# A Mamba block kernel: four row products move from GpSimd to ScalarE, and the exponents' matmuls come one unit later

## The diff under test

- ScalarE makes RH for chunks 3 to 7, head by head (four operations of 128x128 with a scale for each partition), before it takes the exponential of the chunk two before; GpSimd still makes RH of chunks 0 to 2 and RL of all.
- TensorE's exponents come one unit later: chunk 1 after unit 14 (was 13), chunks 2 to 7 within and after units 15 to 17 (were 14 to 16).
- Units 12 and 13 of z go through silu before the first exponential.
- GpSimd's split of the fourth weight block comes after the rows of chunk 0, no longer ahead of `aL`.

```diff
-        AFTER = {11: 0, 13: 1, 14: 3, 15: 5, 16: 7}
-        MIDWAY = {14: 2, 15: 4, 16: 6}
+        AFTER = {11: 0, 14: 1, 15: 3, 16: 5, 17: 7}
+        MIDWAY = {15: 2, 16: 4, 17: 6}
+        EARLY_Z = 2
+        R_POOL = 3
...
+        def r_free(engine, c):
+
+            if c >= 2:
+                engine.wait_ge(lt_ps, c - 1)
+                if n_carried(c - 1):
+                    engine.wait_ge(ec_ps, n_carried(c - 1))
...
             def r_of(c):
 
-                if c >= 2:
-                    pool.wait_ge(lt_ps, c - 1)
-                    if n_carried(c - 1):
-                        pool.wait_ge(ec_ps, n_carried(c - 1))
-                pool.tensor_tensor(RH[:, c % 2], over_heads(U[:, :]), heads(f(aH[:, c, :])), ALU.mult
-                                   ).then_inc(r_made, 1)
+                r_free(pool, c)
+                if c < R_POOL:
+                    pool.tensor_tensor(RH[:, c % 2], over_heads(U[:, :]), heads(f(aH[:, c, :])), ALU.mult
+                                       ).then_inc(rh_made, 1)
                 pool.tensor_tensor(RL[:, c % 2], over_heads(U[:, :]), heads(f(aL[:, c, :])), ALU.mult
-                                   ).then_inc(r_made, 1)
+                                   ).then_inc(rl_made, 1)
...
             step(a[:, :, :], dt[:, :, :], expA[:, :].unsqueeze(1).broadcast_to([P, TILES, HEADS]), ALU.mult)
-            split_w(3)
-
             pool.wait_ge(a_hi, 1)
...
             for c in range(TILES):
+                if c == 1:
+                    split_w(3)
                 if c == 3:
                     split_w(4)
                 r_of(c)
...
+            def rows_of_a(c):
+
+                r_free(act, c)
+                for h in range(HEADS):
+                    ins = act.activation(RH[:, c % 2, h, :], U[:, :], ACT.Copy, scale=f(aH[:, c, h:h + 1]))
+                ins.then_inc(rh_scaled, 1)
+
+            for u in range(CONV_UNITS, CONV_UNITS + EARLY_Z):
+                z_silu(u)
             act.wait_ge(sp, 1)
+            act.wait_ge(a_hi, 1)
             for c in range(TILES):
+                if R_POOL <= c + 2 < TILES:
+                    rows_of_a(c + 2)
                 decays(c)
                 if c in (1, 2):
                     wo_hi_of(c - 1)
-            for u in range(CONV_UNITS, IN_UNITS):
+            for u in range(CONV_UNITS + EARLY_Z, IN_UNITS):
                 z_silu(u)
...
             def exponents(c):
 
-                pe.wait_ge(r_made, 2 * (c + 1))
+                if c < R_POOL:
+                    pe.wait_ge(rh_made, c + 1)
+                else:
+                    pe.wait_ge(rh_scaled, c - R_POOL + 1)
+                pe.wait_ge(rl_made, c + 1)
```

More of the change, by code:

```diff
@@ L219, in build @@
         dtT_ps, dtT_in = sem("dtT_ps"), sem("dtT_in")
-        r_made, lt_ps, ec_ps, xb_ps, cb_ps = (sem(n) for n in ("r_made", "lt_ps", "ec_ps", "xb_ps", "cb_ps"))
+        rh_made, rh_scaled, rl_made = sem("rh_made"), sem("rh_scaled"), sem("rl_made")
+        lt_ps, ec_ps, xb_ps, cb_ps = (sem(n) for n in ("lt_ps", "ec_ps", "xb_ps", "cb_ps"))
         lt_masked = sem("lt_masked")
@@ L778, in _, with z_silu @@
             conv_silu(CONV_UNITS - 1)
+            def z_silu(u):
+                b, hf, g = in_unit(u)
+                act.wait_ge(proj, u + 1)
+                act.activation(ZT[:, 2 * (b - 3) + g, half(hf)], ps[u % 6][:, :], ACT.Silu).then_inc(z_act, 1)
             def decays(c):
@@ L787, in decays @@
                                    ).then_inc(ec_exp, 1)
[L789 to L792, removed]
             def rows_xb(c):
```

## The computation

```python
def mamba2(x, w_in, conv_w, conv_b, A_log, D, dt_bias, w_out):
    zxbcdt = x @ w_in.T
    z, xs, Bs, Cs, dt = jnp.split(zxbcdt, ...)
    xBC = silu(causal_conv(concat(xs, Bs, Cs)) + conv_b)
    dt = softplus(dt + dt_bias)
    a = (dt * -exp(A_log))            # (B, c, H, Q) with Q = 128
    cs = cumsum(a, -1)
    Ldec = where(tri, exp(cs[..., :, None] - cs[..., None, :]), 0.0)
    att = einsum('bchqn,bchkn->bchqk', Cc, Bc) * Ldec
    Yd = einsum('bchqk,bchkp->bchqp', att, Xdt)
    ...                               # states, Yo = C . prev . exp(cs)
    return ((Yd + Yo) + D * xs) * silu(z) @ w_out.T
```

## The kernel as it stood

| what | before |
|---|---|
| median of three runs | 475.82 us |
| profiled execution: own time, span | 476.0 us, 474.3 us |
| TensorE busy (share of the span) | 458.6 us (97%) |
| GpSimd, VectorE, ScalarE busy | 249.9, 322.9, 190.1 us |
| granted TensorE clock | 0.999 |
| first matmul of the exponents of chunks 0, 1, 6, 7 starts at | 54.22, 61.58, 74.36, 77.25 us |
| `front(0)` starts its first transpose at | 83.94 us |
| 66 to 78 us: TensorE, GpSimd, ScalarE busy | 10.58, 12.00, 4.55 us of 12.00 |

### Profiler output for the unedited kernel

How to read it: one execution, slowest core, us unless ns; L and a number is a source line. 1 busy time by engine, 2 the same in 40 slices (tenths; PEclk the granted TensorE clock), 3 DMA queues, 4 the chain that set the end, 5 groups by cost and what they waited for, 6 DMA issues and landing times.

```text
span 474.3 us, 6143 instructions
## 1 busy us (share of the span) xinstructions
PE 458.6 (97%) x2143; PEld 371.2 (78%) x2143; DVE 322.9 (68%) x487; ACT 190.1 (40%) x301; POOL 249.9 (53%) x228
## 2 busy tenths in 40 slices
PE   6999989999899999999999999999999999999995
PEld 5878866676568888888888888888888888888885
DVE  3688999589975965365454673333788947788785
ACT  5577666242332252423423443222323634465200
POOL 4343979678943276788788732222232610047771
PEclk9999999999999999999999999999999999999999
DMA  7411134100200011112111216666212220000112
GB/s 281 168 46 46 45 108 164 44 1 0 91 0 0 26 65 46 44 44 84 51 44 44 69 63 160 174 173 167 50 43 49 44 48 9 0 1 1 46 44 88
DMA packets 32362, 31.67 MB, mean 67 GB/s; under 512 B 15312, under 2 KB 25808, under 8 KB 32336
## 3 DMA queue, kind: packets, MB, share of 16 engines
q1 hardware_dynamic: 32336, 31.34, 21.7%
HBM read 27.06 MB, written 4.26 MB: 66 GB/s over the span
## 4 chain that ended last, share of the span: by engine, by line
PE 73%; DVE 11%; POOL 6%; issue 5%; ACT 3%; DMA 1%; SPq 0%; POOLq 0%; DVEq 0%; ACTq 0%
PE ps L1059 12%; PE ps L1060 12%; PE ps L1061 12%; PE ps L1279 7%; PE ps L1278 7%; PE ps L1280 7%; PE ps L1448 5%; PE ps L1447 5%; DVE xr L1858 3%; PE ps L1391 2%; PE ps L1392 2%; DVE xn L1488 2%; POOL RH L542 1%; POOL HS L688 1%; DVE yg L1642 1%
## 5 line engine op out<-in xcount | busy, mean ns | idle before, releaser
L1059 PE MATMUL ps<-AH,WH 128*128 128x512 f32 (+1 forms) x160 | 60.4, 378 | 0.9 <-DVE AL L402 0.9
L1061 PE MATMUL ps<-AH,WL 128*128 128x512 f32 (+1 forms) x160 | 58.9, 368 | 0.0
L1060 PE MATMUL ps<-AL,WH 128*128 128x512 f32 (+1 forms) x160 | 58.9, 368 | 0.0
L1059 PE MATMUL ps<-WH,AH 128*128 128x512 f32 x112 | 43.8, 391 | 0.0
L1061 PE MATMUL ps<-WH,AL 128*128 128x512 f32 x112 | 43.6, 389 | 0.0
L1060 PE MATMUL ps<-WL,AH 128*128 128x512 f32 x112 | 43.6, 389 | 0.0
L514 POOL TENSOR_TENSOR WL<-wraw,WH 128x1024 fp32r<-128x1024 f32 x9 | 23.7, 2637 | 36.1 <-ACT WH L860 14.6
L1785 DVE TENSOR_TENSOR AL<-hraw,AH 128x1024 fp32r<-128x1024 f32 x12 | 21.5, 1832 | 31.1 <-ACT AH L951 31.1
L669 POOL TENSOR_TENSOR WL<-wraw,WH 128x1024 fp32r<-128x1024 f32 x6 | 14.7, 2454 | 44.0 <-ACT WH L961 33.8
L1059 PEld LDWEIGHTS ps<-AH,WH 128*128 128x128 f32 x160 | 30.1, 188 | 7.3 <-issue 1.7
L1060 PEld LDWEIGHTS ps<-AL,WH 128*128 128x128 f32 x160 | 30.1, 188 | 5.1 <-issue 0.2
(11 more groups left out here) (253 smaller groups left out, 1272.8 us busy)
## 6 DMA issues: line engine op xcount, KB each, us to landing
wraw<-w_stream SPq DMA_DIRECT2D x25, 512.0 KB, 3.3
GU<-gu_table SPq DMA_DIRECT2D x64, 88.0 KB, 2.6
DN<-dn_table SPq DMA_DIRECT2D x64, 32.0 KB, 1.8
out<-xr SPq DMA_DIRECT2D x7, 256.0 KB, 2.0
xr<-x_rows SPq DMA_DIRECT2D x3, 512.0 KB, 7.0
oraw<-oct_raw SPq DMA_DIRECT2D x1, 1056.0 KB, 9.8
wraw<-w_out SPq DMA_DIRECT2D x2, 512.0 KB, 3.3
DN<-dn_table SPq DMA_DIRECT2D x64, 12.0 KB, 1.7
```

What stands on the lines that cost most here:

```text
L1059: pe.matmul(out_ap, sH, mH, start=start, stop=False)
L1060: pe.matmul(out_ap, sH, mL, start=False, stop=False)
L1061: return pe.matmul(out_ap, sL, mH, start=False, stop=stop)
```

## Forecast, written ahead of the run

ScalarE's ring of 3.1 us a chunk was to replace GpSimd's 2.9; with table load and silus the front begins at 84.0 us against 83.94, 0 to 0.3 us either way: 475.7 us, range 474.2 to 477.8.

## On the chip

Run time went up by 0.83%.

The changed kernel takes 480.69 us (median of seven runs, 479.17 to 482.12) against 476.08 us for the kernel before in the same series (475.63 to 477.83). The ratio is 1.0083, with a 95% interval of 1.0059 to 1.0106: the change makes the kernel slower by about 0.8%.

A forecast was written before the change was run, and what follows sets the result against it.

The forecast's parts named there:

- The loop: ScalarE makes chunk c+2's rows after chunk c's exponents and before its exponential, which frees the bank; 3.1 us with a state.
- the four row operations: ScalarE's high rows for one chunk, inside the loop: estimated at 0.7 us from times of 128x512 and 128x256 operations.
- four matmuls: TensorE's part of the loop for a chunk that carries a state: some 1.2 us.
- two exponentials: ScalarE's exponentials in the loop for a chunk that carries a state: 1.1 us.
- the wake-up: Last member of the loop for a chunk that carries a state: 0.1 us.
- the chunks with a state: Chunks that carry a state: one turn of the loop was put at 3.1 us, not less than GpSimd's 2.9.
- the one without: Chunk 4, whose turn was said to need 2.1 us.
- the sum: TensorE's forecast times: chunk 1 at 63.0, chunk 7 at 79.9 (77.25 before), front of chunk 0 at 84.0 (83.94 before).
- one pace of 2.9 us a chunk: Before the change, between 61 and 78 us, chunks were said to follow each other at GpSimd's pace, RH plus RL.
- The wait of 1.18 us before chunk 1: TensorE's idle time there before the change, read as waiting for the first exponential; the change was to remove it.
- The end: After chunk 7: exponentials end at 81.65, then table load 1.28 and two silus 1.1 us, to the front at 84.0.
- The way to the slower side: ScalarE's small operations cost 0.3 us, not 0.18, lengthening five turns by 0.5 us: 478.1 us; slower by over 0.3%: chance 0.27.

## Afterwards

### Why the prediction was wrong

The prediction was no measurable change, 475.7 us, with a range of 474.2 to 477.8 us. The kernel took 480.69 us against 476.08, a ratio of 1.0083 (1.0059 to 1.0106), slower and outside the range.

**The cause.** ScalarE makes the high rows for the chunk after next in four operations of 128x128, and they stand ahead of the exponential that frees the bank for TensorE's next exponents. That puts 1.19 us into a loop of matmuls, row products and two exponentials, which then takes 3.66 us a chunk, while TensorE's own work in a turn is 2.31 us and the kernel before took 2.30 to 2.89 us a turn. TensorE's six turns, from the exponents of chunk 1 to those of chunk 7, take 19.78 us, where they took 15.67. With nothing changed but the order on ScalarE, row products behind the exponentials, they take 14.67 us and the kernel takes 474.67 us against 476.76 for the kernel before beside it (ratio 0.9951, 0.9930 to 0.9972). With the high rows back on GpSimd it takes 475.9 us (ratio 0.9982, 0.9964 to 0.9999).

**The loop was seen, a term of it was too small.** The prediction had this loop, with its members in this order. It put the four row operations at 0.7 us, 0.18 each, from operations of 128x512 and 128x256 that read PSUM: hardly more than the 0.60 us of one operation of 128x512, as if time went down with the elements all the way. This is the step that failed. Measured they take 0.30 us each from start to start, 1.19 in all, though each has only 128 columns; a 128x256 copy out of PSUM was 0.38 us long, and so is this one with half of the elements (0.386). The other members held: four matmuls 1.2 us and measured 1.27, two exponentials 1.1 and 1.06, the wake-up 0.1, for which no row was given, and 0.14. For the chunks with a state the turn was put at 3.1 us and is 3.66; for the one without, 2.1 and 2.76. Chunk 1 to 7 was 16.9 us in the sum and is 19.8: these 2.9 us are nearly the whole miss in the mechanism. With one operation of 128x512 in place of the four, which leaves out the separate scale of each head, the turn is 3.11 us and the kernel takes 477.64 us (ratio 1.0021, 1.0003 to 1.0039), so a turn as short as I forecast gives nearly the time I forecast. The Trainium skill, page "VectorE: DVE Perf Modes", section "The TRN2 errata — SBUF-src ops pay a fixed extra latency per instruction", gives ScalarE 224 cycles plus one for each element at 1.2 GHz when source and destination are in SBUF; by that page a 128-column operation is an estimated 0.293 us and four are 1.17, and the trace, at 0.297 us from start to start and 1.19 in all, agrees.

**The other steps.** The prediction read one pace of 2.9 us a chunk, GpSimd's, over the whole stretch before the change. That was misread: the first three turns took 2.30 to 2.40 us and only the last three 2.87 to 2.89, so the new turns of 3.1 us were set against a pace that held for half of the stretch. The sum itself did not use it. The wait of 1.18 us before chunk 1 was read as the wait for the first exponential and expected to go: it went, and chunk 1 starts 8.99 us after chunk 0, against 8.8 in the sum. The end was put at 4.1 us from chunk 7 to the front, which is the first transpose of the attention part, bound by table load and silu on ScalarE: it is 4.20 us, and the front does wait for silu, 0.35 us. Before the change 6.69 us lay between the two.

**The way to the slower side** was named, with the right mechanism: small operations at 0.3 us each, five turns longer by 0.5 us, 478.1 us. The operations were 0.3 us and the turns longer by 0.56 to 0.66. It was given too little weight: a chance of 0.27, and its own time lay outside the range. The rest, up to 480.69 us, is in part a dip of the granted clock, about 1 us in this profile, before any instruction of the change runs.

**What was not seen** is how much slack the change opened. The exponents one unit later are worth having: with all rows on GpSimd and the rest of the change kept (the later place, the two early silus, the moved split) the front comes 1.94 us sooner than before. With the exponents back in their old place and ScalarE making rows, the front comes 2.20 us later than in the changed kernel, and the kernel takes 481.52 us (ratio 1.0111, 1.0083 to 1.0140). So two parts of the change pull in opposite directions, and the sum of both was judged where each should have been priced alone.

One thing stays open: the kernel with the row products behind the exponentials is 1.2 us faster by median than the one with all rows on GpSimd, though both reach the front after 27.8 us. Part of it goes with the granted clock, whose median is 0.998 in the ten executions of the first and 0.995 in those of the second; the executions at 0.997 or more have medians of 474.11 and 474.69 us, 0.6 us apart. What makes the rest stays open. The later chunk 0 in the profile of the second (57.33 us, against 55.69) is no larger dip: its first product with weights already starts late, at 11.52 us against 9.38.

### What to carry to other kernels

When work is handed to an idle engine, ask where in that engine's order it stands, not how busy the engine is: ScalarE, busy 41% of the span, was the wrong place ahead of the exponential (3.66 us a turn, 19.78 for the six) and a good one behind it (2.31 us in the last turns, 14.67 for the six), with the same instructions. Price small operations by the number of operations, from a row of the same shape and the same memory, and not by dividing a large one. If the term that decides between faster and slower is extrapolated, let the range hold what it gives at its upper bound.

### What the runs showed of the hardware that I had not expected

**The granted clock dips with TensorE busy.** Stretches of TensorE in the changed kernel (us, busy with count, granted clock, share of DMA, GB/s):

```profile
32.00:34.00 2.00, 2.00 (x17) 1.00 0.00 0
34.00:36.00 2.00, 2.00 (x12) 0.87 0.03 8
36.00:38.00 2.00, 2.00 (x6) 0.50 0.75 262
38.00:40.00 2.00, 2.00 (x8) 0.77 0.00 0
```

Between 36 and 38 us the granted clock is 0.50, the lower level of 1.2 GHz, though the engine had been busy for the whole of the stretch before; six matmuls run where the profile of the kernel before has eleven, at clock 1.00:

```profile
36.00:38.00 2.00, 2.00 (x11) 1.00 0.73 242
```

No instruction of the change has run by then. Four of the six profiles have the dip: the changed kernel, and those with the rows behind the exponentials, with GpSimd making all rows and with one row operation. In these 45.7 to 46.6 us lie between the first product with weights and chunk 0; in the two without it, the kernel before and the one with the old place of the exponents, 44.7 and 44.5. What brings the dip about no run here shows. In the 25 runs of the kernel before beside the experiments, those with a clock of 0.997 or more over the span took 475.15 to 476.27 us, and those at 0.989 to 0.996 took 476.76 to 479.49. So a difference of 1 us between two medians can come from the clock alone.

**VectorE and GpSimd slow each other down.** VectorE's mask of a chunk takes 0.69 us in the changed kernel where GpSimd is idle, and seven of them took 10.20 us before, 1.46 each, while GpSimd made rows (the first line is of the changed kernel, the second of the one before):

```profile
71.17 0.69 DVE L1596 TENSOR_TENSOR LT<-LT,U 128x512 f32<-128x512 f32 x1 [2.70 <-ACT LT L795]
67.55 10.20 DVE L1573 TENSOR_TENSOR LT<-LT,U 128x512 f32<-128x512 f32 x7
```

GpSimd's product goes from 1.04 to 1.48 us in the same way. The Trainium skill, page "GPSIMD Engine Reference", section "8. Key points", says that GpSimd shares its SBUF interfaces with VectorE and that VectorE instructions with two SBUF inputs contend with it; the mask has two, and the trace agrees, 0.69 against 1.46 us. The change took that contention away from the first five masks only (the last three take 5.58 us beside GpSimd's split of the output weights) and gained nothing by it, since VectorE then waited 2.44 to 2.96 us for the next exponential.
